# Two scan layers with two expert feed-forwards: sums of layer 0 by accumulated transpositions, and the second feed-forward's first batch front beside the last scan states

## What was changed

Sums: every group is now added up by transpositions, layer 0 as well; D * u is made by ScalarE and comes first into the bank, and VectorE only copies the sum. As y then stands in tokens x features, the gate is no longer multiplied with y by GpSimd ahead of its transposition, but by VectorE behind it, in PSUM. Front: the code of the front moves from `stage_ffn1` into a class `Fronts`; batch 0 runs in the last 15 steps of the scan, two pieces a step, with buffers of its own, its gathers issued from step 46 of the last 64. The weights of the shared feed-forward are requested when the tiles that they overwrite are read, near the last states.

```diff
 def add_up(g, i):                                        # TensorE
-    ...
-        nc.tensor.matmul(YS[:, :], ident[:, :], hC[ring(g * NS + u[0])], start=v == 0,
-                         stop=v == len(units[g]) - 1).then_inc(sum_done, 1)
+    if i == 0:
+        at_least(pe, y_done, g)
+        pe.wait_ge(pre_read, min(g + 2, GROUPS))
+        pe.wait_ge(ud_done, g + 1)
+        turned(Y[:, g % (B * NJ), :], True, False)
+    pe.wait_ge(hC_done, g * NS + i + 1)
+    turned(hC[ring(g * NS + i)], False, i == NS - 1).then_inc(sum_done, 1)
...
-                    if i == 1 and across(g):
+                    if i == 1:                           # ScalarE: D * u, now in both layers
...
 def dve_y(dve, g):
+    gy = g % (B * NJ)
+    dve.wait_ge(sum_done, (g + 1) * NS)
+    nc.vector.tensor_copy(Y[:, gy, :], YS[:, :]).then_inc(y_done, 1)
-        nc.vector.scalar_tensor_tensor(Y[:, gy, :], Y[:, gy, :], dsk[k][:, j:j + 1], YS[:, :],
-                                       ALU.mult, ALU.add).then_inc(y_done, 1)
...
-                if name == "pool" and i == 8:
-                    eng.wait_ge(self.y_done, g + 1)
-                    self.past(eng, "zg_done", g + 1)
-                    nc.gpsimd.tensor_tensor(v, v, Y[:, g, :], ALU.mult).then_inc(self.S["v_done"], 1)
...
                     if n == self.ADD[r]:
                         past(dve, "vtr_done", t0 + r + 1)
+                        if r == 0:
+                            dve.wait_ge(self.y_done, b * NJ)
+                        gated = banks[r][:, :].rearrange("p (j s) -> p j s", j=NJ)
+                        nc.vector.tensor_tensor(gated, gated, Y[:, t0:t0 + NJ, r * P:(r + 1) * P], ALU.mult).then_inc(S["gated_done"], 1)
+                        past(dve, "gated_done", t0 + r + 1)
                         nc.vector.tensor_tensor(X[:, t0 + r, :], X[:, t0 + r, :], banks[r][:, :], ALU.add).then_inc(S["x_done"], 1)
...
+            GATHER, FRONT = 46, 49
...
+                if b == 2 * B - 1:
+                    self.front(name, eng, n)
...
+            def front(self, name, eng, n):
+                fr = self.fronts
+                if name == "sp" and n == self.GATHER:
+                    self.past(eng, "lg_done", T)
+                    fr.router(eng)
+                if name == "pool" and self.GATHER <= n < self.GATHER + NJ:
+                    if n == self.GATHER:
+                        eng.wait_ge(self.ex.S["y_out"], 16 * self.ex.N)
+                    fr.gather(eng, n - self.GATHER)
+                at = range((n - self.FRONT) * 2, (n - self.FRONT) * 2 + 2) if n >= self.FRONT else ()
+                for p in at:
+                    self.front_piece(name, eng, p)
...
             def after(self, name, eng):
-                if name == "pool":
-                    return
...
                 if name == "sp":
-                    eng.wait_ge(self.ex.S["y_out"], 16 * self.ex.N)
+                    eng.wait_ge(self.dBu_done, 2 * B * NJ * NS)
+                    eng.wait_ge(self.hC_done, 2 * B * NJ * NS - 8)
+                    self.fronts.gate_up(eng)
+                    eng.wait_ge(self.hC_done, 2 * B * NJ * NS)
+                    self.fronts.down(eng)
+                for p in range((NJ * NS - self.FRONT) * 2, self.fronts.PIECES):
+                    self.front_piece(name, eng, p)
...
             def walk(eng, shared, front, route, name):
-                for p in range(PER_FRONT * SUB_):
-                    front(0, p)
```

More of the change, by code:

```diff
@@ L113, in sem, with kept_sem @@
             return held[-1]
+        kept = []
+        def kept_sem(name):
+            kept.append(nc.alloc_semaphore(name=name))
+            return kept[-1]
         def clear_semaphores():
@@ L409, in scan_stage, with when @@
             hC = [wk(6), wk(7), wk(8), wk(19)]
[L410 to L426, removed]
+            side.y_done, side.dBu_done, side.hC_done, side.zeroed = y_done, dBu_done, hC_done, zeroed
+            Y_AT = 1
             def ring(s):
                 i = s % NS
[L431 to L442, removed]
+                return i % 4 if s // NS >= side.FOUR else i % 3 if i < NS - 1 else 1
+            def when(i):
+                return max(i + 1, Y_AT + 2)
             def steps():
@@ L538, in tensor @@
                 for g, i, vb, n in steps():
[L539 to L543, removed]
+                    if g and i == 0:
+                        add_up(g - 1, NS - 1)
+                    if i == Y_AT + 1 and g < GROUPS - 1:
                         at_least(pe, y_done, g)
@@ L546, in tensor @@
                         dt_proj(g + 1)
[L547 to L550, removed]
+                    for a in range(NS):
+                        if when(a) == i:
+                            add_up(g, a)
                     side.step("pe", pe, vb, n)
-                for v in range(len(units[-1])):
-                    if when(GROUPS - 1, v) >= NS:
-                        add_up(GROUPS - 1, v)
+                add_up(GROUPS - 1, NS - 1)
                 side.after("pe", pe)
@@ L655, in dve_hC @@
                 if was is not None:
[L656 to L661, removed]
+                    dve.wait_ge(sum_done, was + 1)
+                if s == side.FOUR * NS + 3:
                     side.past(dve, "vtr_done", B * NJ)
@@ L689, in vector @@
                         dve_hC(dve, s - 1)
-                    if i == y_at[g] and g:
+                    if i == Y_AT and g:
                         dve_y(dve, g - 1)
@@ L1321, in vector, with __init__, mine, ys_b @@
                     nc.vector.scalar_tensor_tensor(sg, sg, 0.5, self.U[:, 0:self.F], ALU.mult, ALU.mult).then_inc(S["h_done"], 1)
+        class Fronts:
+            PIECES = 40
+            NL = E + 1
+            WIDE = ((0, 2), (2, 6), (6, FS // P))
+            def __init__(self, w):
+                self.w = w
+                names = ("x_done own_done mean_done root_done z_done tanh_done silu_done vt_done x2_done "
+                         "mean2_done rstd_done xn_done xtr_done xT_done lg_done lg_read half_done sig_done")
+                self.C = {a: kept_sem("fr_" + a) for a in names.split()}
+                self.w_in, self.dw_in, self.r_in = [kept_sem(f"f1_weights_in{c}") for c in range(3)], kept_sem("f1_down_in"), kept_sem("f1_router_in")
+                self.ga_in, self.xn_out = [kept_sem(f"f1_gathered{q}") for q in range(4)], [kept_sem(f"f1_xn_out{q}") for q in range(2)]
+                slots = [W[:, 512 * i:512 * (i + 1)] for i in range(12)]
+                self.rows = [slots[0:4], [wk(16 + q) for q in range(4)]]
+                self.v = [slots[4:8], [wk(8 + j) for j in range(NJ)]]
+                self.zth = [slots[8:12], [wk(2 + j) for j in range(NJ)]]
+                self.xn = [[wk(16), wk(17)], [wk(0), wk(1)]]
+                xTb = [work[:, 12 * 512:16 * 512]] + [Y[:, 4 * b:4 * b + 4, :].rearrange("p t l -> p (t l)") for b in range(B - 1)]
+                self.xTb = [a.rearrange("p (c l) -> p c l", c=DK) for a in xTb]
+                self.VT, self.XT, self.LG = [[bank[5], bank[5]], [bank[4], bank[5]]], bank[6], bank[7]
+                self.own, self.stats = 0, [0] * NJ
+            def mine(self, ins):
+                self.own += 1
+                ins.then_inc(self.C["own_done"], 1)
+                return self.own
+            def ys_b(self, t):
+                return self.rows[t >= 2 * NJ][t % 4]
+            def router(self, sp):
+                sp.dma_start(rw[:, 0:DK * self.NL].rearrange("p (c e) -> p c e", c=DK),
+                             self.w["router"].rearrange("(c p) e -> p c e", p=P)).then_inc(self.r_in, 16)
+            def gate_up(self, sp):
+                src = self.w["shared_gate_up"].rearrange("(c p) f -> p c f", p=P)
+                for c, (lo, hi) in enumerate(self.WIDE):
+                    for o in (0, FS):
+                        sp.dma_start(sgu[:, :, o + lo * P:o + hi * P], src[:, :, o + lo * P:o + hi * P]).then_inc(self.w_in[c], 16)
+            def down(self, sp):
+                sp.dma_start(sdw, self.w["shared_down"].rearrange("(c p) n -> p c n", p=P)).then_inc(self.dw_in, 16)
+            def keep(self, sp, t):
+                sp.wait_ge(self.C["xn_done"], t + 1)
+                sp.dma_start(xn_d[t], self.xn[t >= NJ][t % 2]).then_inc(self.xn_out[t % 2], 16)
+            def gather(self, pool, t):
+                if t == 2 * NJ:
+                    pool.wait_ge(self.C["xtr_done"], NJ)
+                    for q in range(2):
+                        pool.wait_ge(self.xn_out[q], 32)
+                at_least(pool, self.C["x_done"], t - 3)
+                nc.gpsimd.indirect_dma_start(
+                    out=self.ys_b(t), out_offset=None, in_=ys_d[0][:, :],
+                    in_offset=bass.IndirectOffsetOnAxis(ap=slot[:, 0, t:t + 1].bitcast(U32), axis=0)).then_inc(self.ga_in[t % 4], 16)
+            def gpsimd(self, pool, b, p):
+                t0 = b * NJ
+                if b < B - 1 and 8 <= p < 8 + NJ:
```

(120 more changed lines are left out.)

212 lines of the change are left out of this document (38 added, 174 removed).

## The program it belongs to

```python
x = x + mixer0(ctx, layernorm(x))   # state = state * exp(d * A) + (d * u) * B;  y = sum_n state_n * C_n
x = x + ffn0(layernorm(x))          # y = (y + D * u) * silu(z), transposed to tokens x features
x = x + mixer1(ctx, layernorm(x))
x = x + ffn1(layernorm(x))          # shared part + top-1 (layer 0) or top-2 (layer 1) of 8 experts
```

## Baseline

| what | value |
|---|---|
| median of 3 | 2214.89 us |
| the profiled execution's own time, its span | 2219.78 us, 2218.0 us |
| busy over the span: TensorE, VectorE, ScalarE, GpSimd | 1891.8, 1382.2, 859.7, 993.6 us |
| 500 to 700 us (layer 0): TensorE, VectorE, GpSimd busy; granted clock | 166.54, 183.75, 134.89 us; 0.96 |
| 700 to 900 us: TensorE, VectorE, GpSimd busy; granted clock | 141.67, 162.38, 128.50 us; 0.80 |
| 1300 to 1354 us (last states): TensorE, VectorE busy; granted clock | 31.03, 46.36 us; 0.59 |
| 1354 to 1400 us (front of batch 0): TensorE, VectorE busy; granted clock | 19.56, 24.31 us; 0.52 |
| L510, accumulated transpositions of layer 1, x1024 | 177.1 us busy |
| VectorE's waits for TensorE's sums, 300 to 800 us | 6.4 + 2.2 us |

### Profiler output for the unedited kernel

The page is one execution under the profiler, slowest core; times in us unless marked ns, Lnnn a source line. Parts: engine busy times, 40 slices in busy tenths (PEclk is TensorE's granted clock), DMA queues, the critical chain, the costliest instruction groups (busy, mean ns, idle before and its releaser), DMA issues. The chain is left out here.

```text
span 2218.0 us, 20008 instructions
## 1 busy us (share of the span) xinstructions
PE 1891.8 (85%) x5807; PEld 941.3 (42%) x5807; DVE 1382.2 (62%) x1893; ACT 859.7 (39%) x1388; POOL 993.6 (45%) x879
## 2 busy tenths in 40 slices
PE   8846778779688676799999963999999999999997
PEld 2212233334233443455555532555455555555553
DVE  6799998899889886798889887564211111011100
ACT  5746554546465445456565641110011111111111
POOL 0057766676667647566666664110741110111111
PEclk9978799899899689899999965899999999999998
DMA  5099300301302104767868705212656665666554
GB/s 195 29 307 198 152 10 10 152 14 47 127 39 101 70 24 171 286 238 269 326 230 331 274 29 197 74 57 87 235 163 175 182 177 172 171 188 177 175 155 150
DMA packets 102630, 341.71 MB, mean 154 GB/s; under 512 B 16944, under 2 KB 17968, under 8 KB 84480
## 3 DMA queue, kind: packets, MB, share of 16 engines
q1 hardware_dynamic: 89008, 312.09, 41.1%
q0 software_dynamic: 13520, 28.40, 5.8%
HBM read 276.53 MB, written 65.74 MB: 154 GB/s over the span
## 5 line engine op out<-in xcount | busy, mean ns | idle before, releaser
L630 POOL TENSOR_TENSOR work<-work,big 128x512 f32<-128x512 f32 x512 | 652.6, 1278 | 336.4 <-DVE bank L686 335.1
L686 DVE TENSOR_TENSOR_SCAN bank<-bank,work 128x512 f32<-128x512 f32 x512 | 624.5, 1220 | 92.4 <-ACT bank L588 63.6
L588 ACT ACTIVATE bank<-work,An 128x512 f32<-128x512 f32 x512 | 347.4, 690 | 297.0 <-DVE work L663 295.4
L529 PE MATMUL bank<-work,ident 128*128 128x512 f32 x512 | 302.7, 696 | 136.4 <-DVE work L663 111.0
L663 DVE TENSOR_TENSOR work<-bank,big 128x512 f32<-128x512 f32 x512 | 343.7, 671 | 4.4 <-PE bank L529 3.4
L1783 PE MATMUL bank<-Y,big 128*128 128x512 f32 x528 | 257.9, 592 | 0.0
L510 PE MATMUL bank<-ident,work 128*128 128x128 f32 x1024 | 177.1, 308 | 87.9 <-DVE work L663 87.8
L1621 POOL DMA_INDIRECT out_rows<-Y,meta x39 | 61.3, 1572 | 376.1 <-ACT Y L1293 260.2
L1316 DVE SCALAR_TENSOR_TENSOR work<-work,bank 128x352 f32<-128x352 f32 (+1 forms) x62 | 35.9, 579 | 307.2 <-ACT work L1306 307.2
L529 PEld LDWEIGHTS bank<-work,ident 128*128 128x128 f32 x512 | 93.8, 212 | 309.4 <-DVE work L663 233.1
L510 PEld LDWEIGHTS bank<-ident,work 128*128 128x128 f32 x1024 | 135.1, 157 | 190.6 <-DVE work L663 146.2
(11 more groups left out here) (256 smaller groups left out, 2405.1 us busy)
## 6 DMA issues: line engine op xcount, KB each, us to landing
big<-bc_d SPq DMA_DIRECT2D x64, 1024.0 KB, 6.7
work<-gate SPq DMA_DIRECT2D x39, 704.0 KB, 4.3
work<-up SPq DMA_DIRECT2D x39, 704.0 KB, 4.1
W<-gate SPq DMA_DIRECT2D x23, 1024.0 KB, 4.9
W<-up SPq DMA_DIRECT2D x23, 1024.0 KB, 4.9
W<-down SPq DMA_DIRECT2D x23, 1024.0 KB, 5.3
work<-down SPq DMA_DIRECT2D x39, 512.0 KB, 3.8
work<-xs_d SPq DMA_DIRECT2D x62, 256.0 KB, 4.9
```

What stands on the lines that cost most here:

```text
L529: nc.tensor.matmul(YS[:, :], ident[:, :], hC[ring(g * NS + u[0])], start=v == 0, stop=v == len(units[g]) - 1).then_inc(sum_done, 1)
L588: nc.scalar.activation(H[i % 4][:, :], delta[g % 2], ACT.Exp, scale=An[vb // B][:, g % NJ, i:i + 1]).then_inc(dA_done, 1)
L630: nc.gpsimd.tensor_tensor(dBu[i % 2], du[g % 2], Bb[:, i, :], ALU.mult).then_inc(dBu_done, 1)
L686: nc.vector.tensor_tensor_scan(H[i % 4][:, :], H[i % 4][:, :], dBu[i % 2], 0.0, ALU.mult, ALU.add).then_inc(scan_done, 1)
```

## A guess before measuring

VectorE was taken to bound the kernel while layer 0's states are scanned, busy 183.75 of 200 us. From 2215 us, 16 for layer 0 and 6 for the front came off, giving 2193; predicted 2194 us, range 2172 to 2214.

## Timing with the edit

The edit cost 0.87% of the run time.

The changed kernel takes 2235.78 us (median of 7 runs, 2231.86 to 2240.15) against 2216.62 us before it (7 runs). The ratio is 1.0087, with a 95% interval of 1.0071 to 1.0102. Its profiled execution spans 2236.2 us.

A forecast was written before the change was run, and what follows sets the result against it.

The forecast's parts named there:

- The move of the front gains 6 us: End of layer 0's scan: the serial 42 us become 36, with VectorE's 22 us of front work becoming 28 to 31.
- 25 to 30 us of VectorE's waits go in layer 0: Layer 0's scan: VectorE waits 17.8 us for GpSimd, 13.7 for TensorE's down-projection, 8.6 for its sums; 25 to 30 go.
- TensorE loses 0.5 us a state in layer 0, 120 us in all, off the path: Layer 0's sums: transpositions replace the identity product, cutting TensorE's work by 120 us over 256 states, nearly all off the path.
- The gates cost VectorE 11 us: Layer 0: 16 gate multiplications move from GpSimd to VectorE at 0.68 us each, 11 us on the path.
- Layer 0 gains 16 us: Layer 0: 25 to 30 us of waits go, gates add 11 us, so about 16 us are gained.
- The way to slower: Layer 0: lower TensorE clock, no wait goes, gates cost 11 us, front stalls scan by 10: 2232 us; slower 0.10.

## Afterwards

### Why the prediction was wrong

I forecast 2194 us (the terms add up to 2193), with a gain of 16 us in layer 0 and of 6 us at the end of the scan; the change costs 19 us and the kernel takes 2235.78 us. Of the 42 us between forecast and measurement 18 belong to the front, for which I forecast 6 us gained and which by itself costs 12, and 16 to layer 0, which gains nothing; the rest is open. The main cause of the measured slowdown is the order in which the engines take up the front's pieces beside the last states. With the front's move alone the kernel took 2228.91 us, 0.51% more than before. With the whole change, and only VectorE's pieces put one step behind TensorE's and ScalarE's and GpSimd's two, it took 2212.79 us, 23 us less than the changed kernel and 0.17% less than before, with the same instructions on every engine.

- *The move of the front gains 6 us, as its VectorE work of 22 us becomes 28 to 31 beside a busy GpSimd and all else is hidden.* The price of the work held, at its low end: over the stretch from state 46 of the last 64 to the first shared product VectorE was busy for 5.9 us more (59.3 against 53.4). The gate operation on two SBUF tiles took 1.16 us on the mean beside the scan and 0.67 us in the serial version: two of the four ran beside GpSimd's products and took 1.91 and 1.39 us, the two others 0.68. The Trainium skill, in "GPSIMD Engine Reference", section "Specifications", says that GpSimd's SBUF interfaces are shared with VectorE and contended for by VectorE instructions with two SBUF inputs; the gate operation agrees. The normalisation, which reads one SBUF tile, got dearer too, with 0.99 us on the mean against 0.54. The step that failed is that only VectorE's own work would lengthen the scan: its waits for the other engines beside the last states were put at nothing. It was idle for 29.5 us of the 88.8, more than the 22.7 of 76.1 in the serial version. Each of the last three states took 6.7 us where 1.72 us had been enough, in a ring through VectorE, TensorE and ScalarE: product with C, TensorE's sums, logits and transposition, ScalarE's copy, the next exponential, the next scan. With ScalarE's pieces alone one step later, VectorE's wait for the exponential fell from 12.7 to 2.1 us, the stretch to 80.9 us and the kernel to 2225.9 us. With all engines staggered VectorE was idle for 9.5 us and the stretch took 67.4 us.
- *25 to 30 us of VectorE's waits go in layer 0.* This step failed. The waits for GpSimd are 17.7 us in 300 to 800 us after and 17.8 before: the gate multiplications that GpSimd lost had filled its own idle time. Nine of the twelve waits are a small ring of the same kind as the one at the end of the scan: GpSimd stands idle for 3.5 to 4.1 us until VectorE has aggregated the statistics of a norm, takes its small step of the norm, and only then makes the product for which VectorE's next scan waits 1.6 us. That is read from the traces of both kernels; no run moved that step. The waits for TensorE fell from 22.3 to 18.5 us only.
- *TensorE loses 0.5 us a state in layer 0, 120 us in all, off the path.* It lost less: 0.39 us a state in 300 to 700 us (from 1.13 to 0.74), and 55 us over the whole kernel. In 300 to 740 us it had 44 us less to do; its granted clock was 0.84 there and not 0.93, and a shared product took 655 ns and not 603, so the sums got cheaper and the shared products dearer.
- *The gates cost VectorE 11 us.* Right, in layer 0: they take 0.69 us each, and with them left out of the kernel with the new sums alone, layer 1 began 11 us earlier. The whole kernel was then 6.5 us shorter, 2210.42 us.
- *Layer 0 gains 16 us.* With the sums' part alone the kernel took 2216.95 us against 2216.55, ratio 1.0008 (0.9997 to 1.002): no gain and no measurable loss. Layer 0 itself got longer, by 3 to 8 us in the profiled executions. That fits the two terms as measured: 11 us of gates came, and all of VectorE's waits in 300 to 800 us fell from 46.4 to 41.0 us, by 5 us and not by 25 to 30.
- *The way to slower.* The rival that I named, a lower clock in layer 0 with no waits gone and front operations that stall the scan by 10 us, gave 2232 us and came nearest. The clock did fall, the waits hardly did, and the stall was there. It had the stall as a supplement of 10 us, though, and not as the main cause, so that its number is so near is in part luck. I gave slower one chance in ten, since I had priced the stall as a side effect and had not followed a single state of the last sixteen through the programs of the engines.
- *What stays open.* The front's part (0.51%) and the sums' part (0.08%) make 0.59%, and the whole change measured 0.87%. The new sums cost 0.4 us by themselves, and 6.9 us on top of the moved front (2235.78 against 2228.91 us). The ends of the intervals just admit that this is chance. If it is not, it lies ahead of the scan of state 46 of the last 64; but profiled executions with the same code up to there reach it at 1319.6 to 1324.8 us, so a single trace doesn't settle it. How much TensorE's lower clock took back in layer 0 is open too.

### What to carry to other kernels

When work is put beside a loop, follow one iteration through the program of every engine: if an engine's side piece waits for something that this iteration's main work feeds, and the engine's main work for the next iteration stands behind it, the iteration becomes as long as the whole chain through the engines. Let each consumer take up its side piece one or two iterations after its producer; here that was worth 23 us with the same instructions. And before you count on the waits for an engine to go when it is relieved, look at what that engine does just before the instruction that is waited for. If it stands idle there, as GpSimd did for some 4 us, it is itself waiting, and less work for it gives nothing back.

### What I had not expected of the hardware

- In 300 to 740 us TensorE was busy for 361.8 us before the change, at a granted clock of 0.93, and for 317.4 us after it, at 0.84; the same 128x512 product took 603 and 655 ns. In the stretch of the last states, with 36 to 38 us busy in 67 to 89, the clock was 0.50 to 0.53, with the front beside them or behind them. The shortest such stretch, of 67.4 us, had 0.53, and the one of 76.1 us before the change 0.52.
- The sum of a float32 bank of 128x512 by four accumulated transpositions takes 0.60 us at full clock (as at 325 to 329 us after the change, granted clock 1.00) and 1.12 us at half clock (in the last states, 0.50), where the product with the identity takes 2 x 0.56 us at a clock of about 0.93.
- VectorE's gate operation on two SBUF tiles in layer 0 became dearer with the change, 1.53 us against 1.38, though GpSimd had less to do (279.2 us against 294.7 in 300 to 740 us). Single ones took 0.90 to 1.83 us in both kernels, so the mean goes by how they fall beside other work; beside what, I did not try.
